# Second feed-forward of a two-layer vision transformer on 33 tiles of 384 consecutive rows, in place of 32 padded pairs of images

### What is the reference?

```python
h = tokens(x)                                    # 64 x 197 x 192
h = h + attention0(layernorm(h))                 # causal, 12 heads, rope
h = h + experts(layernorm(h))                    # top-1 of 4 experts, 192 -> 768 -> 192
h = h + attention1(layernorm(h))                 # causal, 12 heads
h = h + ffn1(layernorm(h))

def ffn1(x):                                     # every row by itself
    hid = gelu_tanh(x @ (w_fc * C0).T + b_fc * c0b)      # 192 -> 768
    return hid @ (w_proj * C1).T + b_proj * c1b          # 768 -> 192
```

### What was edited?

The second attention stores its result as consecutive rows without padding, in two transfers per image. The feed-forward takes tiles of 384 consecutive rows, across the borders of images; 64 x 197 = 12608 rows make 33 tiles, the last with 320 real rows. Loads and stores go by blocks of up to 128 rows. The loops become straight code, and GpSimd fills the four input buffers with zeros at the start.

```diff
@@ attention_phase, SyncE
+        STORES = 1 if embed else 2
-                    sp.dma_start(h_out[i], y[:, i % 2]).then_inc(y_out, 16)
+                    if embed:
+                        sp.dma_start(h_out[i], y[:, i % 2]).then_inc(y_out, 16)
+                    else:
+                        for t, n in ((0, P), (1, T1)):
+                            at = i * TOK + t * P
+                            sp.dma_start(h_out[at:at + n], y[0:n, i % 2, t]).then_inc(y_out, 16)
@@ ffn_phase
-    pairs = IMG // 2
+    tiles = -(-IMG * TOK // TS)
+    NK = TS // P
-        xT = [sb(f"xT{u}", [P, 3, 2, TOK]) for u in range(2)]
-        hid = [sb(f"hid{u}", [P, HC, 2, PADT]) for u in range(2)]
+        xT = [sb(f"xT{u}", [P, 3, TS]) for u in range(2)]
+        hid = [sb(f"hid{u}", [P, HC, TS]) for u in range(2)]
+        def every_step(step):
+            for s in range(tiles + DEPTH - 1):
+                step(s)
+        def pieces(i):
+            whole = min(TS, IMG * TOK - i * TS)
+            return [(k, min(P, whole - k * P)) for k in range(-(-whole // P))]
+        def stored(i):
+            return 16 * sum(len(pieces(n)) for n in range(i))
@@ SyncE
-                src = h_in[bass.ds(2 * i, 2)] if not isinstance(i, int) else h_in[2 * i:2 * i + 2]
-                sp.dma_start(h[p][:].rearrange("p (g t) d -> p g t d", g=2), src.rearrange("g p t d -> p g t d"))\
-                    .then_inc(h_in_sem, 16)
+                for k, n in pieces(i):
+                    at = i * TS + k * P
+                    sp.dma_start(h[i % 4][0:n, k], h_in[at:at + n]).then_inc(h_in_sem, 16)
...
-                    for g in range(2):
-                        sp.dma_start(h_out[2 * i + g, 0:P], y[p % 2][:, 2 * g]).then_inc(y_out, 16)
-                        sp.dma_start(h_out[2 * i + g, P:TOK], y[p % 2][0:T1, 2 * g + 1]).then_inc(y_out, 16)
+                    for k, n in pieces(i):
+                        at = i * TS + k * P
+                        sp.dma_start(h_out[at:at + n], y[i % 2][0:n, k]).then_inc(y_out, 16)
@@ ScalarE
-                        nc.scalar.activation(hid[p % 2][:, m, :, 0:TOK],
-                                             ps_up[m % UP_BANKS][:, 0:2 * TOK].rearrange("p (g t) -> p g t", g=2),
+                        nc.scalar.activation(hid[i % 2][:, m], ps_up[m % UP_BANKS][:, 0:TS],
                                              ACT.Gelu_apprx_tanh, bias=b1[:, m:m + 1]).then_inc(gelu_done, 1)
@@ TensorE
-                            last = mm(ps_up[m % UP_BANKS][:, 0:2 * TOK], w1s[:, ws, m * P:(m + 1) * P].bitcast(F32R),
-                                      xT[p % 2][:, xs].rearrange("p g t -> p (g t)").bitcast(F32R),
+                            last = mm(ps_up[m % UP_BANKS][:, 0:TS], w1s[:, ws, m * P:(m + 1) * P].bitcast(F32R),
+                                      xT[i % 2][:, xs].bitcast(F32R),
...
-                    for g in range(2):
-                        for t in range(2):
-                            for m in range(HC):
-                                last = mm(ps_y[:, g, t * D:(t + 1) * D], hid[p % 2][:, m, g, t * P:(t + 1) * P],
-                                          w2[:, m], start=(m == 0), stop=(m == HC - 1))
+                    for k in range(NK):
+                        for m in range(HC):
+                            last = mm(ps_y[:, k // 2, (k % 2) * D:(k % 2 + 1) * D], hid[i % 2][:, m, k * P:(k + 1) * P],
+                                      w2[:, m], start=(m == 0), stop=(m == HC - 1))
```

More of the change, by code:

```diff
@@ L262, in step @@
                 if i is not None:
-                    at_least(sp, y_out, 16 * i)
+                    at_least(sp, y_out, 16 * STORES * i)
                     sp.wait_ge(y_done, i + 1)
-                    sp.dma_start(h_out[i], y[:, i % 2]).then_inc(y_out, 16)
+                    if embed:
[4 more added lines that the diff above has]
+                            sp.dma_start(h_out[at:at + n], y[0:n, i % 2, t]).then_inc(y_out, 16)
             every_step(step)
-            sp.wait_ge(y_out, 16 * IMG)
+            sp.wait_ge(y_out, 16 * STORES * IMG)
             sp.wait_ge(h_kept, 16 * IMG)
@@ L557, in residual @@
                         dve.wait_ge(hres_in, 16 * (i + 1))
-                        at_least(dve, y_out, 16 * (i - 1))
+                        at_least(dve, y_out, 16 * STORES * (i - 1))
                         nc.vector.tensor_tensor(y[:, i % 2], bank[:, 6, 0:2 * D].rearrange("p (t d) -> p t d", t=2),
@@ L888, in ffn_phase @@
         ident = sb("ident", [P, P])
-        neg_half = sb("neg_half", [P, 4])
+        neg_half = sb("neg_half", [P, NK])
         w1 = sb("w1", [P, 2, HIDDEN])
@@ L894, in ffn_phase @@
         b2 = sb("b2", [P, D])
[L895 to L900, removed]
-        xT = [sb(f"xT{u}", [P, 3, 2, TOK]) for u in range(2)]
-        hid = [sb(f"hid{u}", [P, HC, 2, PADT]) for u in range(2)]
-        y = [sb(f"y{u}", [P, 4, D]) for u in range(2)]
+        h = [sb(f"h{u}", [P, NK, D]) for u in range(4)]
+        stats = sb("stats", [P, NK, 6])
+        mv = sb("mv", [P, NK, 2])
+        veps = sb("veps", [P, NK])
+        rstd = sb("rstd", [P, NK])
+        xn = [sb(f"xn{u}", [P, NK, D + DB]) for u in range(2)]
+        xT = [sb(f"xT{u}", [P, 3, TS]) for u in range(2)]
+        hid = [sb(f"hid{u}", [P, HC, TS]) for u in range(2)]
+        y = [sb(f"y{u}", [P, NK, D]) for u in range(2)]
         ps_x = [psum(f"ps_x{n}", [P, 512]) for n in range(2)]
@@ L919, in ffn_phase @@
         c_b2 = sb("c_b2", [P, 3])
-        passed_sp, passed_pool, passed_dve, _ = passed
         weights_in, mixed, consts = sem("weights_in"), sem("mixed"), sem("consts")
@@ L929, in ffn_phase @@
         WEIGHTS = 9
-        STORES = 4
         MIXED = 1 + 2 + 1 + (2 * len(SIZES) - 1 + 3) + 1 + 2 + 1 + 2 + 1 + len(SIZES) + 2 * 3 + 1 + 4
@@ L934, in ffn_phase, with item @@
         block = ctx.enter_context(nc.Block())
[L936 to L943, removed]
+        def item(s, stage):
+            return s - stage if 0 <= s - stage < tiles else None
+        def every_step(step):
[6 more added lines that the diff above has]
+            return 16 * sum(len(pieces(n)) for n in range(i))
         @block.sync
@@ L950, in _, with load, step @@
                 sp.dma_start(dst[:], src).then_inc(weights_in, 16)
-            def load(i, p):
-                wait_apart(sp, h_in_sem, 16 * i, passed_sp)
-                wait_apart(sp, y_done, i - 3, passed_sp)
-                src = h_in[bass.ds(2 * i, 2)] if not isinstance(i, int) else h_in[2 * i:2 * i + 2]
-                sp.dma_start(h[p][:].rearrange("p (g t) d -> p g t d", g=2), src.rearrange("g p t d -> p g t d"))\
-                    .then_inc(h_in_sem, 16)
[L959 to L964, removed]
-                if i is not None:
-                    wait_apart(sp, y_out, 16 * STORES * i, passed_sp)
-                    wait_apart(sp, y_done, i + 1, passed_sp)
-                    for g in range(2):
-                        sp.dma_start(h_out[2 * i + g, 0:P], y[p % 2][:, 2 * g]).then_inc(y_out, 16)
-                        sp.dma_start(h_out[2 * i + g, P:TOK], y[p % 2][0:T1, 2 * g + 1]).then_inc(y_out, 16)
-            pipeline(sp, pairs, DEPTH, FFN_LEAD, step, 4)
-            sp.wait_ge(y_out, 16 * STORES * pairs)
+            sp.wait_ge(consts, 5)
+            def load(i):
+                at_least(sp, h_in_sem, stored(i))
+                at_least(sp, y_done, i - 3)
+                for k, n in pieces(i):
+                    at = i * TS + k * P
+                    sp.dma_start(h[i % 4][0:n, k], h_in[at:at + n]).then_inc(h_in_sem, 16)
+            def step(s):
+                if s == 0:
+                    load(0)
+                if s + 1 < tiles:
+                    load(s + 1)
+                i = item(s, F)
+                if i is not None:
+                    at_least(sp, y_out, stored(i))
+                    sp.wait_ge(y_done, i + 1)
+                    for k, n in pieces(i):
+                        at = i * TS + k * P
+                        sp.dma_start(h_out[at:at + n], y[i % 2][0:n, k]).then_inc(y_out, 16)
+            every_step(step)
+            sp.wait_ge(y_out, stored(tiles))
         @block.gpsimd
@@ L976, in _, with step @@
             nc.gpsimd.memset(neg_half[:], -0.5).then_inc(consts, 1)
-            for u in range(2):
+            for u in range(4):
                 pool.wait_ge(consts, u + 1)
[L979 to L983, removed]
+                nc.gpsimd.memset(h[u][:], 0.0).then_inc(consts, 1)
+            def step(s):
+                i = item(s, L)
                 if i is not None:
-                    wait_apart(pool, mv_done, 4 * (i + 1), passed_pool)
+                    pool.wait_ge(mv_done, NK * (i + 1))
+                    at_least(pool, xn_done, NK * i)
                     nc.gpsimd.tensor_scalar_add(veps[:], mv[:, :, 1], EPS).then_inc(veps_done, 1)
@@ L988, in step @@
```

(87 more changed lines are left out.)

### Where does the old version spend its time?

One profiled execution on the slowest core, in us unless ns is written; L12 is line 12 of the kernel. 1 busy time (PEld: TensorE's weight loads), 2 busy tenths in 40 slices (PEclk: granted clock), 3 DMA queues, 4 the chain that ended last, 5 costly groups with the idle time before them and its releaser, 6 DMA issues. The chain is left out here.

```text
span 3506.8 us, 89520 instructions
## 1 busy us (share of the span) xinstructions
PE 3168.5 (90%) x35304; PEld 2870.8 (82%) x35304; DVE 1808.5 (52%) x4287; ACT 1262.8 (36%) x2038; POOL 1102.4 (31%) x1640
## 2 busy tenths in 40 slices
PE   7999999999999866659999869999999999599999
PEld 6888888888888756549999758888888888499999
DVE  4666666666666555543433235555555554344443
ACT  1333333333333311123333225555554544133332
POOL 3333333333333346630000145444554443100000
PEclk9999999999999955569999979999999999699999
DMA  2222222222222142311221112222222221111111
GB/s 91 77 70 79 81 79 70 79 79 71 77 81 79 41 156 81 93 57 55 58 59 55 56 47 67 67 67 67 67 68 67 67 66 46 58 49 48 48 48 38
DMA packets 177852, 237.55 MB, mean 68 GB/s; under 512 B 40802, under 2 KB 163938, under 8 KB 177506
## 3 DMA queue, kind: packets, MB, share of 16 engines
q1 hardware_dynamic: 161122, 213.09, 18.7%
q0 software_dynamic: 16384, 19.54, 2.0%
HBM read 147.92 MB, written 83.26 MB: 66 GB/s over the span
## 5 line engine op out<-in xcount | busy, mean ns | idle before, releaser
L601 PE MATMUL a_bank<-a_QKT 17*70 17x70 f32 (+3 forms) x12288 | 503.2, 293 | 47.1 <-DVE a_mx L497 24.6
L601 PEld LDWEIGHTS a_bank<-a_QKT 17*70 17x70 f32 (+3 forms) x12288 | 389.0, 162 | 146.6 <-issue 124.7
L700 PE MATMUL a_bank<-a_wqkv,a_xs 128*70 128x288 f32 (+5 forms) x2560 | 429.6, 316 | 0.5 <-DVE a_mx L497 0.5
L298 POOL TENSOR_SCALAR_AFFINE_SELECT a_probs<-a_probs 128x256 f32<-128x256 f32 (+2 forms) x768 | 387.5, 540 | 102.1 <-ACT a_probs L428 78.2
L700 PEld LDWEIGHTS a_bank<-a_wqkv,a_xs 128*128 128x128 f32 (+1 forms) x2560 | 360.0, 172 | 11.1 <-issue 0.6
L497 DVE TENSOR_REDUCE a_mx<-a_bank 128x8 f32<-128x1584 f32 x128 | 231.4, 1808 | 264.2 <-PE a_bank L601 264.2
L637 PE MATMUL a_bank<-a_w_tok,a_patches 128*128 128x192 f32 x1536 | 308.2, 338 | 18.2 <-DVE a_wqkv L462 16.3
L341 POOL TENSOR_TENSOR a_qkv<-a_rc,a_rs 128x384 f32<-128x384 f32 (+1 forms) x128 | 138.9, 1085 | 512.2 <-DVE a_rs L489 512.2
L637 PEld LDWEIGHTS a_bank<-a_w_tok,a_patches 128*128 128x128 f32 x1536 | 246.4, 192 | 25.3 <-issue 19.2
L1136 PE MATMUL f_ps_y<-f_w,f_hid 128*128 128x192 f32 x1536 | 257.3, 328 | 0.7 <-ACT f_hid L1003 0.7
L1136 PEld LDWEIGHTS f_ps_y<-f_w,f_hid 128*128 128x128 f32 x1536 | 248.7, 190 | 2.4 <-ACT f_hid L1003 1.0
(11 more groups left out here) (171 smaller groups left out, 5485.3 us busy)
## 6 DMA issues: line engine op xcount, KB each, us to landing
a_patches<-in_patches SPq DMA_DIRECT2D x64, 768.0 KB, 4.4
h_attn<-a_y SPq DMA_DIRECT2D x128, 192.0 KB, 1.9
h_embed<-a_h SPq DMA_DIRECT2D x64, 192.0 KB, 1.8
a_h_res<-h_embed SPq DMA_DIRECT2D x64, 192.0 KB, 4.4
r_h<-h_attn SPq DMA_DIRECT2D x32, 384.0 KB
a_h_before<-h_attn SPq DMA_DIRECT2D x64, 192.0 KB, 2.4
h_experts<-a_h SPq DMA_DIRECT2D x64, 192.0 KB, 2.6
a_h_res<-h_experts SPq DMA_DIRECT2D x64, 192.0 KB, 2.5
```

Of the source, the lines that this page charges most:

```text
L298: return nc.gpsimd.affine_select(out=probs, in_=probs, compare_op=ALU.is_ge, fill=0.0, base=0, pattern=[[0, n], [1, probs.shape[-1]]], cha ...
L601: return mm(out, QKT[i % 4][lanes, left, l0:l1], QKT[i % 4][lanes, right, r0:r1], tile_position=(32 * j, 0), skip_group_check=True, **flags)
L700: last = mm(bank[0:n, b + j, 0:wide[j]], xs[i % 2][:, x, t * P:t * P + n].bitcast(F32R), wqkv[:, ws, j * wide[0]:j * wide[0] + wide[j]].bi ...
```

### How long did it take before?

| | |
|---|---|
| time, median of 3 | 3517.08 us (3512.4 to 3517.78) |
| profiled execution | 3508.54 us, span 3506.8 us |
| TensorE busy | 3168.5 us (90%) |
| VectorE / ScalarE / GpSimd busy | 1808.5 / 1262.8 / 1102.4 us |
| 3100 to 3150 us (feed-forward): TensorE, VectorE, ScalarE, GpSimd | 50.00, 20.85, 14.49, 3.78 us |
| granted TensorE clock in that stretch | 1.00 of full speed |
| DMA share in that stretch | 0.14 |

### Did it help?

New time over old: 0.9839, so faster.

The kernel took 3456.85 us (median of 4, 3451.69 to 3458.83) against 3517.43 us for the kernel before (median of 4). The recorded ratio is 0.9839, with a 95% interval of 0.9819 to 0.9859, and that of these two medians is 0.9828. That is 60.6 us less by the medians, 57 by the recorded ratio, and 50 to 64 us less by its interval. The predicted time was 3459 us.

What follows compares the result with a forecast made beforehand. TensorE was taken to bound the second feed-forward, which ends the kernel: 32 x 14.20 = 454.4 us becomes 33 x 11.99 = 395.7, saving 58.7, with 1 us allowed for additions; 3517.08 falls to 3459 us, range 3450 to 3468.

Steps and rivals of the forecast that it cites:

- The period was read from a stage that already ran these shapes: Second feed-forward: the expert stage already runs the new shapes and counts at 11.99 us a tile, against 14.20 a pair before.
- The check: Second feed-forward: scaling the rows of the old pair gives 5.31 + 0.65 + 5.91 = 11.87 us, a saving of 62.7 us.
- The predicted saving: Second feed-forward: 32 x 14.20 = 454.4 us before, 33 x 11.99 = 395.7 after, 58.7 us less, all on the path.
- Nothing but TensorE sets the period: Second feed-forward: VectorE and ScalarE are busy under half the time, so TensorE alone sets the 14.20 us a pair.
- What goes is padding: Second feed-forward: down projection on 384 rows instead of 4 blocks of 128, 36 matmul records for 48; transposes 6 for 8.
- What was added costs nothing: Second attention's extra store vanishes beyond some 0.5 us; feed-forward transfers have slack; 1 us allowed for all, straight code included.
- The one way in which the change was feared to make the kernel slower: Second attention: second store delays row maxima copies; over 0.9 us an image cancels the saving; chance of slower 0.02.
- The size of the pair: Second feed-forward before the change: up 5.45, transposes 0.87 and down 7.88 us make 14.20 us a pair.

### Why was the prediction right?

**The main cause.** The second feed-forward needs fewer matmul calls. TensorE does its up projection, transposes and down projection one after the other, with no gap in the chain. A call of the down projection leaves two records, and these fell from 48 in each of 32 steps to 36 in each of 33, 348 fewer in all. At the measured 0.1625 us a record that is 57 us, against 58.1 us saved from the first up projection to the end of the span. With a fourth block of calls put back into each tile, and everything else as in the changed kernel, the down projection of a tile went from 6.12 to 8.07 us, 64 us in the stage, and the time rose to 3518.33 us, 1.0024 times the kernel before.

**The period was read from a stage that already ran these shapes: right.** The expert stage of the kernel before showed 11.99 us from one up projection to the next, and the new feed-forward has 12.00. The predicted saving was 58.7 us; from the first up projection to the end of the span it was 58.1, and by the timed medians 60.6.

**The check, which scaled the three pieces of the old step to the new shapes: it missed in two terms that partly offset each other.** It said 5.31 + 0.65 + 5.91 = 11.87 us, 0.13 too little. The up projection measured 5.22 and the down projection 6.12. The step that failed was to scale the down projection by its records as if its start were free. With six transposes between the last up projection and the down projection, where there were eight, the last gelu is not yet done, and the weight loads of the down projection stand for it, 0.28 us a tile against 0.08 a pair before. With a wait for each chunk of gelu in place of all six, the down piece fell to 5.85 us and the tile to 11.72. With two idle transposes added instead, the tile stayed at 12.00 us in the one execution profiled. So the stand is real, the change uncovered about 0.2 us of it, and the two transposes (0.22 us) that the check counted as saved were worth nothing. The expert stage has the same six transposes, and its loads stood 10.1 us for gelu in 37 tiles, 0.27 each, so its period held this wait already. The up projection was scaled from 5.45 us, the longest in the steady part of the stage; from the mean of 5.41 it would be 5.27, and why it came out at 5.22 stays open.

**"Nothing but TensorE sets the period", because VectorE and ScalarE are busy for under half of the time: not quite.** ScalarE's gelu of the last chunk delays TensorE by that 0.28 us a tile, although ScalarE has idle time left. The busy share does not show it, and the forecast was safe from it only because the period that it used held the wait.

**"What goes is padding": true of the calls, not of the rows.** With the 59 padded rows of every second block cut out of the down projection of the old kernel, and the calls kept, it took 3513.33 us, ratio 1.0008 (0.9990 to 1.0025): a matmul on 69 rows took 326 ns and one on 128 took 329. Packing rows across images paid here because it removed a block's calls.

**What was added costs nothing: right as far as tried.** With the straight code and the two stores per image alone, on the old pairs, the time was 3512.38 us, ratio 1.0005 (0.9988 to 1.0021). The one way in which the change was feared to make the kernel slower, that the second store would hold up the copies of the row maxima in the second attention, did not happen: that stage took 1004.2 us before, 1004.5 after and 1002.2 with straight code and stores alone. The smaller loads and stores of the feed-forward and its zeroed buffers were not tried alone. From the last result of the attention to the first up projection it took 35.2 us before and 35.0 after, and the tile takes no longer than that of the expert stage.

**Left open.** The size of the pair was taken as 14.20 us from one pair of the chain; over many pairs it is 14.16, which is 1 us in all, as much as was allowed for the added parts and not needed. The kernel that waits for gelu by chunk came out 19 us below the changed kernel by the timed ratios where its trace shows 9 to 10; whether the rest is more than scatter was not settled.

### What carries over to other kernels?

Where a stage is a gapless chain on TensorE, count its calls and multiply by the measured time of one; padding mattered here when it added a call, and rows cut from the weight side inside a call were worth nothing. If another stage of the same kernel already runs the new shapes in the same order, its period is the estimate to prefer to scaled pieces, since it holds the waits too. After work is taken out between a producer and its consumer, look for the wait that it used to cover, and do not count that work as saved: here it was the last gelu, and waiting for it chunk by chunk took it off again. Look for such a wait in the rows of the weight loads, as the matmuls can show the engine as fully busy.

### What did the runs show that was not expected?

- In the down projection the weight load of 69 columns took 141 ns, that of 128 columns 190 ns: 0.74 of the time for 0.54 of the columns. The loads of the transposes, with 128 columns, took 140 ns in the same run, so the columns alone do not set the length; what else does was not tried.
- The feed-forward itself repeats to a tenth of a microsecond. From the first residual to the last it took 439.5 us in the kernel before, in the one with straight code and in the one with the rows cut. The untouched stages ahead do not: in these same three profiles the second attention's first load was issued at 2005.9, 2004.8 and 2020.2 us. A difference of a few microseconds is better read from the stage than from the span.
